# Attention loop of a graph kernel: TensorE's step of the softmax chain moves behind the next pair of sums

### What does this kernel compute?

```python
q = (x @ Wq + bq).reshape(n, HEADS, DIM_OUT)      # HEADS = 8, DIM_OUT = 32
k = (x @ Wk + bk).reshape(n, HEADS, DIM_OUT)
v = (x @ Wv + bv).reshape(n, HEADS, DIM_OUT)
scores = jnp.einsum('ehd,ehd->eh', q[src], k[dst]) / jnp.sqrt(DIM_OUT)
m = segment_max(scores, dst)
e = jnp.exp(scores - m[dst])
z = segment_sum(e, dst)
p = e / jnp.maximum(z[dst], 1e-16)
out = segment_sum(v[src] * p[:, :, None], dst)
```

### Which lines change?

In each of the four quarters PE did `sums` of the pair, then `near`, then its chain step. Now it does `near`, then the `sums` of the following pair (the first pair of the next turn in the last quarter), then the chain step. The sequence of `sums` and `near` relative to each other stays an alternation, as it was; each chain step now stands one `sums` later in it. Nothing else is changed.

```diff
                     for p in range(SG):
-                        sums(old, p)
                         near(t if p < 2 else t.plus(1), (p + 2) % SG)
+                        sums(old if p < SG - 1 else old.plus(1), (p + 1) % SG)
                         if w and p == 0:
                             chain(t, w, 0)
                         if w and p == 1:
                             chain(t, w, 1)
                         if w and p == 3:
                             chain(t, w, 2)
                         if before and p == 1:
                             chain(t, before, 3)
```

### What did one profiled run look like?

The page is one execution under the profiler, slowest core; times in us unless marked ns, Lnnn a source line. Parts: engine busy times, 40 slices in busy tenths (PEclk is TensorE's granted clock), DMA queues, the critical chain, the costliest instruction groups (busy, mean ns, idle before and its releaser), DMA issues. The chain is left out here.

```text
span 3703.5 us, 55464 instructions
## 1 busy us (share of the span) xinstructions
PE 2909.2 (79%) x12662; PEld 2370.3 (64%) x12662; DVE 3388.3 (91%) x9121; ACT 2193.7 (59%) x5961; POOL 2007.1 (54%) x2404
## 2 busy tenths in 40 slices
PE   2645454487888888788847799999999999999785
PEld 2433343366666666566636688888888888888574
DVE  8999999699999999999977499999999999999877
ACT  3225553255555555565548577777777777777467
POOL 1000000577777777777700477777777777777200
PEclk9767767799999899999979899999999999999898
DMA  2111000788888888788836667666666666666361
GB/s 59 43 56 42 21 29 15 221 248 250 250 253 250 246 243 256 246 248 246 249 92 183 185 198 193 190 191 189 190 190 189 191 190 189 191 190 189 82 130 56
DMA packets 295229, 635.60 MB, mean 172 GB/s; under 512 B 78196, under 2 KB 147122, under 8 KB 294656
## 3 DMA queue, kind: packets, MB, share of 16 engines
q0 software_dynamic: 141312, 463.96, 42.6%
q1 hardware_dynamic: 153602, 168.11, 16.5%
HBM read 587.26 MB, written 44.65 MB: 171 GB/s over the span
## 5 line engine op out<-in xcount | busy, mean ns | idle before, releaser
L2469 POOL DMA_INDIRECT area<-d_xr,col x880 | 899.4, 1022 | 478.5 <-DMA col<-by_src_edge_cols 215.1
L2562 PE MATMUL ms_near_a<-low,ms_hotT 128*128 x1760 | 531.6, 383 | 45.6 <-issue 26.1
L2066 PE MATMUL at_out<-at_pv,at_hot 128*128 128x264 f32 x1760 | 528.0, 427 | 14.5 <-ACT at_pv L2158 10.4
L2020 POOL DMA_INDIRECT low<-d_qv,col x440 | 456.9, 1038 | 143.0 <-issue 133.5
L2563 PE MATMUL ms_near_c<-tab_c,ms_hotT 128*128 x1760 | 525.7, 380 | 0.0
L2046 PE MATMUL at_kx<-area,tab_c 128*128 x1760 | 488.6, 404 | 21.9 <-issue 15.8
L2046 PEld LDWEIGHTS at_kx<-area,tab_c 128*128 128x128 f32 x1760 | 359.0, 206 | 89.9 <-issue 24.8
L2562 PEld LDWEIGHTS ms_near_a<-low,ms_hotT 128*128 128x128 f32 x1760 | 328.4, 189 | 114.0 <-issue 68.3
L2066 PEld LDWEIGHTS at_out<-at_pv,at_hot 128*128 128x128 f32 x1760 | 344.5, 207 | 83.5 <-ACT at_hot L2139 19.0
L2582 PE MATMUL ms_out<-ms_more,ms_hot 128*128 128x257 f32 x1408 | 368.8, 385 | 10.6 <-DVE ms_hot L2696 6.0
L2563 PEld LDWEIGHTS ms_near_c<-tab_c,ms_hotT 128*128 128x128 f32 x1760 | 334.6, 190 | 48.8
(11 more groups left out here) (375 smaller groups left out, 6525.8 us busy)
## 6 DMA issues: line engine op xcount, KB each, us to landing
tab_c<-by_dst_marks SPq DMA_DIRECT2D x110, 512.0 KB, 5.6
ms_near_no<-by_src_near SPq DMA_DIRECT2D x110, 224.0 KB, 4.0
area<-d_xr,col POOLq DMA_INDIRECT x880
d_qv<-low SPq DMA_DIRECT2D x10, 1120.0 KB, 5.0
low<-d_qv,col POOLq DMA_INDIRECT x448, 4.3
d_xr<-mid_hm SPq DMA_DIRECT2D x5, 1128.8 KB, 7.3
first_x<-in_x_dram SPq DMA_DIRECT2D x5, 1120.0 KB
tab_c<-in_x_dram SPq DMA_DIRECT2D x5, 1120.0 KB, 7.2
```

The costliest lines, as they stand in the source:

```text
L2020: pool.indirect_dma_start(out=ring[t.n % SLOTS][:, k, :], out_offset=None, in_=m.d_qv, in_offset=bass.IndirectOffsetOnAxis(ap=col[:, t.h, ...
L2066: last = TE.matmul(out[:, p % 2, 0:AW], hot[:, t.h % 2, j, :], pv[:, t.h % 2, j].rearrange("p h d -> p (h d)"), start=(k == 0), stop=(k == ...
L2469: pool.indirect_dma_start(out=far_rows(t, p)[:, k, :], out_offset=None, in_=m.d_xr, in_offset=bass.IndirectOffsetOnAxis(ap=col[:, t.h, SPA ...
L2562: TE.matmul(near_a[:, (SPAN * p + k) % 4, 0:TW], rows, m.tab_a[:, bass.ds(at, TW)], start=True, stop=True)
```

### What were the times without the change?

| what | value |
|---|---|
| profiled execution | 3705.63 us, span 3703.5 us |
| whole span: PE / DVE / ACT / POOL busy | 79% / 91% / 59% / 54% |
| 1100 to 1300 us (attention): PE busy | 167.10 of 200 us, granted clock 0.91 |
| the same: DVE busy | 192.85 of 200 us |
| the same: POOL busy, DMA share | 154.61 of 200 us, 0.81 |
| gathers of attention (L2020, into `low`) | 440, 1038 ns mean |
| `add` (L2238), 640 to 1850 us | 413, 479 ns mean |

### What happened to the run time?

New time over old: 1.0014, so close to no change.

In 24 runs of each kernel the changed one took 3709.43 us (3702.36 to 3714.9) and the one before 3703.91 us (3697.98 to 3708.69): ratio 1.0014, 95% interval 1.0007 to 1.0020. That is within 0.2% of the kernel before, and on the slower side of it, by 5.5 us. A second comparison of the same two kernels, 10 runs of each, gave 3711.58 against 3706.01 us, 5.6 us; 18 more runs of the kernel before beside them took 3707.15 us, 4.4 us less than the changed one.

A forecast was written before the change was run, and what follows sets the result against it. The prediction took VectorE, busy 192.85 of 200 us, with gathers almost as slow, to bound the attention loop. It counted 3 us from the loop and 4 from the drain: 3706.5 - 7 = 3699.5 us, range 3688 to 3710 us.

The forecast's parts named there:

- within 0.2%: Whole kernel: the case that its time stays within 0.2% of the kernel before, given a chance of 0.48.
- Waits for sums would go: Attention loop: VectorE's waits for sums, 14.6 us in 28 waits, are what the change can give back.
- Most of it would be lost to the gathers: Attention loop: VectorE would reach the ends of gathers sooner and wait there; 3 us of the 14.6 counted as gain.
- The rhythm of VectorE against the gathers: Attention loop: more gathers slowed by starting during weighting, 0.12 us more per turn in 110 turns, 13 us back, for 3713 us.
- The drain: After the last gather: sums behind chain step 3 now run before it, ending add waits of 2.05 and 2.08 us; minus 4 us.
- The chain steps come later at no cost: Attention loop: chain steps come one pair of sums later, under 1 us, hidden by existing waits or slack; nothing counted.

The follow-up runs named there:

- second pair of traces: The kernel before and the changed kernel, each traced once more with no edit: 3706.01 us and 3711.58 us.

### Why was the prediction right or wrong?

The forecast was 3699.5 us, 7 us faster, with a range from 3688 to 3710 us. Against the medians of the 24 runs the change cost 5.5 us instead. The measured median lies in the range, but the kernel went the other way, and "within 0.2%" held. The loop is the attention loop; a weighting is VectorE's multiply of the gathered v rows by their weights; the drain runs from the start of the last gather to the last add of sums to the table.

**Main cause.** The stream of gathers sets the end of the attention loop, and it waits for nothing that the change makes earlier. With the order changed the waits of VectorE for sums up to 1850 us fell from 14.6 us to 0.8, and its waits for landings of gathers rose from 14.4 to 30.9 us. The experiments show that this is the limit: without every eighth gather the old order took 3681.1 us and the new one 3672.4 us; with the weights read from PSUM, so that the weighting held no gather up, they took 3690.7 and 3671.0 us. The same rewrite is worth 8.7 and 19.8 us there, and costs 5.5 us where the gathers set the pace.

**Waits for sums would go: right.** In the loop all but 0.8 us of them went, since a pair of sums no longer stands behind a chain step that waits for VectorE.

**Most of it would be lost to the gathers: right, but not taken to its end.** The forecast read that GpSimd (POOL), which issues the gathers, waits for nobody, and still counted 3 of the 14.6 us as gain from the loop. This is the step that failed, together with the effect of VectorE's new rhythm on the gathers, which the sum put at nothing. If the stream never waits, then nothing that VectorE does sooner can bring its end forward, and the count had to be zero, plus or minus whatever the new rhythm does to the stream itself. In place of a gain of 3 us the stream from the first gather to the last grew by 4.15 us, the mean of two traces of each kernel.

**The rhythm of VectorE against the gathers: named, but only as the strongest way to the other side.** Of the parts that the traces name, this is the one that costs time. A gather that starts while VectorE runs a weighting (except in about its last 0.1 us) is held, and ends about 0.82 us after the weighting does: one that started at 1407.04 us, 0.13 us into a weighting that ended at 1408.13 us, took 1.91 us instead of 0.95. When one operand of the weighting lay in PSUM, a gather that started 0.02 us into one took 0.95 us, and the excess of all 872 gathers over 0.947 us each fell from 78.1 to 2.4 us. The next gather starts 0.30 us after the held one ends, that is 1.12 us after the weighting, and from there one starts every 1.25 us. So the distance from one weighting to the next decides how long the next is held. With waits gone from one place of the turn and new ones in another, those distances changed. In the timeline of 208 of the 220 weightings (the first four and the last eight left out), in four kinds of 52 by their place in two turns (the distance is the mean time from the end of the weighting before to its own end, the excess is that of the gathers that start in that kind, summed):

| weighting | before: distance, excess | changed: distance, excess |
|---|---|---|
| even turn, quarter 0 | 5.12, 21.5 us | 4.85, 40.0 us |
| even turn, quarter 2 | 5.12, 5.4 us | 5.13, 5.8 us |
| odd turn, quarter 0 | 4.75, 34.9 us | 5.08, 22.8 us |
| odd turn, quarter 2 | 6.52, 13.4 us | 6.47, 10.3 us |

The distance ahead of the first kind shrank with the waits for sums, 13.3 us of which lay there before and none after, and 44 of its 52 weightings held a gather, where 25 had; the distance ahead of the third kind grew with the waits for landings, 11.1 us there before and 26.3 after, and 38 held one, where 49 had. In the second pair of traces the excess of the first kind rose from 25.3 to 36.8 us and that of the third fell from 30.8 to 25.2. The sum over all gathers rose from 78.1 to 81.6 us, and in the second pair of traces from 76.4 to 81.1 us, on average 4.1 us. The stream grew by 3.5 and 4.8 us, on average 4.15 us: nearly all of its growth is this term. That the two shifts do not cancel is seen in these four traces alone; no run sets the distances by themselves. The Trainium skill (SBUF — State Buffer, "Who interferes with whom") says that a `tensor_tensor` with both inputs in SBUF contends with the reads of GpSimd, and (the same page, "Summary: rules for kernel authors") that the second of the two to issue blocks until the first finishes. This trace agrees for gathers that start in a weighting, with the 1.91 us against 0.95, but not the other way round: the 170 weightings that start while a gather runs took 1213 ns in the mean, the other 50 1219 ns. The first of these sections also tells of a probe in which `tensor_tensor` did not stall a DMA; here it held 178 indirect ones, and the measurement decides. The kernels with PSUM weights agree with that section's other statement, that a VectorE instruction with at most one SBUF input, outside the 2-port perf modes, does not contend with GpSimd.

**The drain: right direction, too large a size.** The forecast took two waits of adds for sums, 2.05 and 2.08 us, as gain, 4 us, and put both sums behind step 3 of the chain. In TensorE's timeline only those of the second wait stood right behind step 3; those of the first stood behind step 1. Both waits did shrink, to 0.52 and 0.20 us. What counts for the end is how soon step 3 hands ScalarE its last weights: they started 2.8 us sooner after the last gather in each pair of traces (27.4 us instead of 30.2 in the first). From them to the last add the time then grew by 1.6 and 0.7 us: with fewer sums left over, TensorE stood idle 2.95 us ahead of 16 matmuls of sums, its granted clock over the first 6 us of them was then 0.54 and 0.72 (1.00 in both traces of the kernel before), and an add waited 3.24 us for the sums in the first pair and 2.69 us in the second. The drain became shorter by 1.2 and 2.1 us, on average 1.65, where 4 had been counted.

**The chain steps come later at no cost: right in the result, not in every reason.** The old place of PE's idle time, 114.4 + 51.2 + 27.2 us at chain steps 3, 1 and 2, was slack. But step 0, which the forecast took to wait for VectorE as well, had no wait in PE's list, and VectorE's own waits for its result rose from 2.0 to 4.0 us and from 1.8 to 4.3 us in the two pairs. Where the gathers set the pace this costs nothing that can be seen.

**What adds up and what stays open.** Plus 4.15 us of gathers and minus 1.65 us of drain make plus 2.5 us for the loop, of 4.45 us between the mean spans of the two pairs. Another 1.4 us lie before the first gather, where nothing was changed and where eight traces scatter from 693.7 to 696.8 us, and about 0.5 us after the loop. I take these for scatter between executions, but four traces do not show that, and the 5.5 us of the medians are explained by name only to about half.

### What carries over to other kernels?

Before counting the waits of the busiest engine as gain, look at whether a stream beside it ever waits. One whose idle time is only its own issue ends when it ends, and a busy share of 77% for POOL, as here with 0.30 us of issue before each gather, is a stream without a gap all the same. Shifting work on an engine that is near such a stream is worth what it does to the stream; take the stream's own limit away first (here one operand of VectorE's weighting in PSUM, 3706.7 to 3690.7 us), and then the reordering pays (3671.0 us, with a higher clock of TensorE as a part of it that was not measured apart). In a drain, look for the step that its last instruction hangs on: here two waits of 4.1 us in all fell to 0.7 us, and the drain became 1.65 us shorter.

### What did the runs show of the hardware that was not expected?

- A 128x1024 f32 multiply of VectorE with both operands in SBUF takes 1.22 us, and one with its second, broadcast operand in PSUM 1.21 us. The first holds up a gather that starts in it, by up to about 1.06 us (longest gather 2.01 us); the second does not measurably (mean gather 948 to 949 ns). The weighting itself does not slow when it starts in a running gather (1213 ns in the mean).
- How long a gather is held depends on where in the weighting it starts, and fewer gathers alone do not end the holding: 104 fewer left 67.3 of 78.1 us of it (118 held ones in 220 weightings instead of 178, each held longer on average). With a change of 0.3 us in the distance of two weightings one kind of weighting held 18.5 us more and another 12.1 us less (11.5 and 5.6 us in the second pair), with almost the same sum.
- TensorE's granted clock from 700 to 1860 us rose from 0.92 to 0.96 when its idle time was spread over more and shorter waits (longest 2.6 us for an input of the sums instead of 4.3 us at the chain), and the matmuls of the sums then took 409 ns instead of 427 in the mean. That the shorter waits are the reason was not tested. It brought nothing to the time as long as the gathers set the pace.
